# A four-layer graph network on one core: one table by feature for both directions of layer 1, and a layer 2 edge pass with rings of eight and weights three chunks behind

## Chip, core and metric

The kernel runs on one core of a Trainium2 chip. The metric is device time in microseconds of one execution. The kernel before takes 23324.85 us, the median of three runs (23309.7 to 23332.37).

## What is computed

12500 nodes with 32 features each, 400000 edges (src, dst), four layers on the same nodes; after each a residual sum and a layer norm. Layer 0 is attention: a softmax over the edges of each dst, and the weighted sum of the rows of src. The two layers that the change touches are, cut to what matters:

```python
# layer 1: both directions of every edge go through one MLP
flow_fwd = concat([x[dst], x[src], edge_attr]);  dest_fwd = dst
flow_bwd = concat([x[src], x[dst], edge_attr]);  dest_bwd = src
h = relu(concat([flow_fwd, flow_bwd]) @ Wf1 + bf1) @ Wf2 + bf2
flow_total = segment_sum(h, concat([dest_fwd, dest_bwd]))
out = relu(flow_total @ Wn1 + bn1) @ Wn2 + bn2
# layer 2: degree-1 spline convolution, 25 kernels of 32x32,
# four of them weighted by edge_attr_2 for each edge
msg_e = sum_s basis[e, s] * (x[one end of e] @ weight[idx[e, s]])
out = segment_mean(msg, other end) + x @ root_weight + bias
```

Layer 3 takes a segment mean of neighbours' rows and one matrix.

## The kernel before

Nodes lie in 98 blocks of 128 (`NB`, `P`); a table by node is [128, 98, width]. The edges are sorted and padded into 944 chunks (`CHX`) of 512 edges, 128 partitions by `TPC` = 4, each chunk with all its dst (or, in the other order, all its src) in one block. A pass over the edges runs over 944 chunks. The helper `staggered` (L1980) writes each engine's loop: it takes stages with lags, and in slot t it issues stage(t - lag) in the order in which they are listed; its loop body holds `ring` chunks (`RING` = 4, `DEEP` = 8), and buffers with an index `r` are rings of that many. Engines meet by semaphores only; between stages `clear_semaphores` (L71) and a barrier of all engines stand, so that stages don't overlap.

- **Layer 0**: `memset(acc)` at L585 in a block ahead of the gathering pass; the attention pass sums into `sums_T` by feature ([33, 98, 128]) with `add_by_feature` (L132); `by_node_again` (L136) turns it with 98 matmuls into `acc`. The layer 1 node block (L1069 on) divides `acc` by its last column (L1111 to L1118), takes the layer norm, clears `acc` (L1122) and makes `flow_parts`.
- **Layer 1 edge pass** (L1349 to L1494), rings of four. POOL gathers the rows of `flow_src`; PE turns the record (L1439), multiplies it by `w_c` (L1445), adds the node parts by a one-hot (L1451); DVE adds the gathered rows (L1485), ACT takes the relu into `H`, whose last column is one (L1422); PE sums the forward half: `on` (one-hots, 128 columns) is loaded, `H` (65 columns) streams (L1461); DVE adds the result to block b of `acc` (L130, 128x65). SP stores the backward half in `flow_back`. PE's order in a slot: flows (lag 1), turn_rec (0), sum_up (2). Before its loop DVE fills `w_c` and `H` with memsets. A block of one instruction then copies `acc[:, :, 64]`, the degrees by dst (L1501).
- **Backward pass**: `collect_by_feature` (L1284) gathers `flow_back` by src and sums into `back_T` [65, 98, 128]; it begins with a memset of that table on DVE (L1330). Its matmul (L1322) loads rows of 65 columns and streams one-hots of 128.
- **Layer 1 node stage** (L1528 on): PE takes the degrees by src out of `back_T` with 98 matmuls of one column (L1557); in 14 steps it turns seven blocks of `acc` (L1048), DVE adds `back_T` (L1599), PE multiplies by Wf2 (L1571), Wn1 (L1578), Wn2 (L1585).
- **Layer 2 edge pass** (L1615 to L1812), rings of four. SP loads the record and the stored one-hots. POOL makes `place` and `apart`, ACT `hat` from it. PE reads the node rows (L1757: twelve matmuls into `ps_g`); DVE multiplies them by `hat` into `U` and `U_last` (L1781, L1784); PE turns them (L1744, L1746); ACT copies them to `U_lo`, `U_hi` (L1711, L1712; two buffers each); PE multiplies by the weights (L1733, L1735: 16 matmul instructions, since each of f32 is issued as two); DVE weighs and adds up (L1789, L1796, L1801, L1808); ACT issues the store. The orders in a slot: PE by_weights (lag 2), turn_U (1), read_nodes (0); DVE add_fours (3), spread_low (0), message (3), weigh (2), add_pairs (2); ACT store (4), hats (0), keep_UT (1). `keep_UT` of chunk c waits for the weighing of c-2 and the turn of c, by_weights of chunk c for `keep_UT` of c, read_nodes of c for `U` of c-1.
- `by_node_again` brings the spline sums back into `acc`; the layer 2 node stage reads it (L1869).

## Time and profile before

| | |
|---|---|
| median of three runs | 23324.85 us |
| the profiled execution | 23319.64 us |
| its span | 23317.9 us |
| PE busy | 18866.5 us, 81% |
| DVE busy | 15263.8 us, 65% |
| POOL busy | 10555.8 us, 45% |
| ACT busy | 6205.9 us, 27% |
| mean granted clock of TensorE | 0.798 of 2.4 GHz |
| DMA | 2163 MB, 93 GB/s over the span |

Busy shares are averages over sixteen stages with barriers between them, so a stage has to be looked at by itself. PE is the column of matmuls, PEld that of weight loads, which run beside matmuls. The clock has two levels, 1.2 and 2.4 GHz (0.50 and 1.00 in the rows). The lines marked "issue" are times in which an engine waited for nothing that the profile shows.

### The profile page before, as it was taken

How to read it: one execution, taken by the hardware profiler on the slowest of the kernel's cores; microseconds unless marked ns; L12 is line 12 of the kernel's file. 1: busy time of each engine (PE TensorE's matmuls, PEld its weight loads, DVE VectorE, ACT ScalarE, POOL GpSimd, SP SyncE). 2: the span in 40 equal slices, each digit the busy share in tenths (PEclk: the TensorE clock that was granted, in tenths of full speed). 3: DMA queues.
4: the chain of work that ended last, by engine and by line, in shares of the span. 5: the costliest groups of instructions: out<-in, count | busy, mean ns of one | idle time of the engine just before them, and what ended most of it. 6: DMA issues, size and time to landing. Idle time of an engine off the chain costs nothing. (4 is left out here: it accounts for less than half of the span.)

```text
span 23317.9 us, 674776 instructions
## 1 busy us (share of the span) xinstructions
PE 18866.5 (81%) x173936; PEld 16079.9 (69%) x173937; DVE 15263.8 (65%) x37526; ACT 6205.9 (27%) x21497; POOL 10555.8 (45%) x12591
## 2 busy tenths in 40 slices
PE   9888888778877779988899998778888887778533
PEld 9777777756667767767677776668888885555322
DVE  7666666655578888865555556646666666656665
ACT  0111111122235532224433331113333331124211
POOL 0677777744444456610033336722222227720375
PEclk9555555555579999989999999979999999965555
DMA  2011111022244454444477774322222221122223
GB/s 114 24 26 26 26 26 26 24 62 64 64 104 133 133 123 125 126 105 183 183 228 228 228 225 119 102 49 68 68 68 68 68 68 47 49 49 83 75 70 57
DMA packets 2158237, 2162.98 MB, mean 93 GB/s; under 512 B 365594, under 2 KB 1863514, under 8 KB 2150490
## 3 DMA queue, kind: packets, MB, share of 16 engines
q1 hardware_dynamic: 1634906, 1330.94, 18.5%
q0 software_dynamic: 387328, 769.26, 14.3%
q10 hardware_dynamic: 135936, 61.93, 0.9%
q8 instruction: 37, 0.61, 0.0%
q14 instruction: 30, 0.25, 0.0%
HBM read 1330.55 MB, written 830.18 MB: 93 GB/s over the span
## 5 line engine op out<-in xcount | busy, mean ns | idle before, releaser
L447 POOL DMA_INDIRECT edges_a<-rec_s,slot x3136 | 3048.1, 972 | 1576.0 <-issue 1537.2
L1400 POOL DMA_INDIRECT rows<-flow_src,idx x944 | 891.5, 944 | 3095.3 <-ACT idx L1410 3076.8
L1733 PE MATMUL ps_v<-w_lo,U_lo 128*128 128x160 f32 x7552 | 1741.6, 312 | 573.6 <-ACT U_hi L1712 573.6
L499 PE MATMUL ps_l<-places,onT_s 98*128 98x98 f32 x6272 | 1927.3, 452 | 0.0
L1237 POOL DMA_INDIRECT rows_xd<-x_src,idx_xd x944 | 1007.1, 1067 | 1626.4 <-ACT idx_xd L1247 1415.2
L499 PEld LDWEIGHTS ps_l<-places,onT_s 98*128 98x128 f32 x6272 | 1718.3, 335 | 33.2 <-issue 0.2
L1733 PEld LDWEIGHTS ps_v<-w_lo,U_lo 128*128 128x128 f32 x7552 | 1204.5, 190 | 670.1 <-ACT U_hi L1712 670.1
L1735 PE MATMUL ps_v<-w_hi,U_hi 128*128 128x160 f32 x7552 | 1643.2, 299 | 0.0
L1781 DVE TENSOR_TENSOR U<-hat,ps_g 128x512 f32<-128x512 f32 x944 | 648.7, 687 | 1213.0 <-PE ps_g L1757 1210.9
L818 PE MATMUL ps_s_sa<-ident,rows_sa 128*128 128x128 f32 x7552 | 1137.5, 296 | 375.2 <-DVE s_max L869 301.4
L646 POOL DMA_INDIRECT rec_sb<-edges_a,idx_sb x944 | 889.5, 942 | 1112.4 <-ACT src_rel L660 728.9
L1686 POOL TENSOR_TENSOR apart<-place,knots 128x40 f32<-128x40 f32 x944 | 239.7, 254 | 2523.7 <-DVE msg L1808 2523.3
L775 POOL DMA_INDIRECT rows_sa<-s_src_rows,idx_sa x944 | 889.6, 942 | 1010.6 <-DVE idx_sa L608 569.7
L546 DVE TENSOR_TENSOR picked<-ps_l,on_src_s 128x392 f32<-128x392 f32 x784 | 443.8, 566 | 1338.7 <-PE ps_l L501 1338.7
L1485 DVE TENSOR_TENSOR pre<-ps_h,rows 128x512 f32<-128x512 f32 x944 | 652.5, 691 | 996.9 <-PE ps_h L1451 975.5
L818 PEld LDWEIGHTS ps_s_sa<-ident,rows_sa 128*128 128x128 f32 x7552 | 958.6, 198 | 448.9 <-DVE s_max L869 314.7
L927 POOL DMA_INDIRECT rows_e<-s_src_rows,idx_e x944 | 1021.1, 1082 | 532.2 <-issue 353.3
L1322 PE MATMUL ps_s_pb<-on_pb,rows_pb 128*32 128x128 f32 x7552 | 960.7, 273 | 343.5 <-DMA rows_pb<-spline_msgs,idx_pb 284.1
L1735 PEld LDWEIGHTS ps_v<-w_hi,U_hi 128*128 128x128 f32 x7552 | 1231.5, 190 | 0.0
L1322 PE MATMUL ps_s_fb<-on_fb,rows_fb 128*65 128x128 f32 x7552 | 980.9, 276 | 297.2 <-DMA rows_fb<-flow_back,idx_fb 237.4
L1260 PE MATMUL ps_s_xd<-rows_xd,on_xd 128*128 128x96 bf16 x3776 | 461.3, 273 | 898.5 <-DMA rows_xd<-x_src,idx_xd 839.3
L967 PE MATMUL ps_s_e<-on_e,H_e 128*33 128x128 f32 x7552 | 1018.6, 279 | 159.2 <-DVE sums_T L134 122.1
(281 smaller groups left out, 50455.7 us busy)
## 6 DMA issues: line engine op xcount, KB each, us to landing
flow_src<-rows_fs SPq DMA_DIRECT2D x944, 256.0 KB
onT<-dst_one_hots SPq DMA_DIRECT2D x1888, 128.0 KB
flow_back<-H SPq DMA_DIRECT2D x944, 130.0 KB
dst_one_hots<-onT_sa SPq DMA_DIRECT2D x944, 128.0 KB
onT_e<-dst_one_hots SPq DMA_DIRECT2D x944, 128.0 KB
rec<-edges_a SPq DMA_DIRECT2D x1888, 64.0 KB
x_src<-rows_xs SPq DMA_DIRECT2D x944, 96.0 KB
s_src_rows<-rows_sb SPq DMA_DIRECT2D x944, 66.0 KB
```

Of the source, the lines that this page charges most:

```text
L447: pool.indirect_dma_start(rows_a, bass.IndirectOffsetOnAxis(ap=slot[:, r, j:j + 1], axis=0), rec[:, r, j, :], None).then_inc(scattered[r], 16)
L499: pe.matmul(ps_l[r % 2][:, j * NB:(j + 1) * NB], onT[:, r % RING, j * P:(j + 1) * P], before, start=True, stop=False)
L646: pool.indirect_dma_start(rec[:, r].rearrange("p j w -> p (j w)"), None, edges_a, bass.IndirectOffsetOnAxis(ap=idx[:, r, :], axis=0)).then ...
L775: pool.indirect_dma_start(rows[:, r].rearrange("p j w -> p (j w)"), None, s_src_rows, bass.IndirectOffsetOnAxis(ap=idx[:, r, :], axis=0)). ...
L818: last = pe.matmul(ps_s[r % 2][:, j * P:(j + 1) * P], rows[:, r, j, D:D + 1].to_broadcast([P, P]), ident[:], start=True, stop=True)
L927: pool.indirect_dma_start(rows[:, r].rearrange("p j w -> p (j w)"), None, s_src_rows, bass.IndirectOffsetOnAxis(ap=idx[:, r, :], axis=0)). ...
L967: last = pe.matmul(ps_s[r % 2][0:D + 1, 0:P], H[:, r % RING, j, :], on[:, r, j, :], start=j == 0, stop=j == TPC - 1)
L1237: pool.indirect_dma_start(rows[:, r].rearrange("p j w -> p (j w)"), None, source, bass.IndirectOffsetOnAxis(ap=idx[:, r, :], axis=0)).then ...
L1322: last = pe.matmul(ps_s[r % 2][0:width, 0:P], rows[:, r, j, :], on[:, r, j, :], start=j == 0, stop=j == TPC - 1)
L1400: pool.indirect_dma_start(rows[:, r, :], None, flow_src, bass.IndirectOffsetOnAxis(ap=idx[:, r, :], axis=0)).then_inc(rows_in[r], 16)
L1733: pe.matmul(o, U_lo[:, r % 2, j * P:(j + 1) * P], w_lo[:].rearrange("k a o -> k (a o)"), start=True, stop=False)
L1735: last = pe.matmul(o, U_hi[:, r % 2, :], w_hi[:, j, :, :].rearrange("k a o -> k (a o)"), start=False, stop=True)
```

## The change

Layer 1: `acc` and the helper that adds to it are gone. One table `flow_sums` [65, 98, 128] is cleared at the start of the layer 1 edge pass; its forward sums are made by feature (H loaded, one-hots streaming, output 65x128) and added there; the degrees by dst are taken out of it by PE; the backward pass adds to the same table without clearing it; the node stage multiplies it directly, without turns, and gets the degrees by src as a difference. Layer 0's division gets a block of its own, and the spline sums a table of their own. Layer 2: the rings of the edge pass grow from four to eight, and the lags move: PE's by_weights from 2 to 3, DVE's weigh and add_pairs from 2 to 3, add_fours and message from 3 to 4, ACT's store from 4 to 6. `U_lo`, `U_hi`, `V` and the PSUM tiles keep two buffers.

```diff
-        def add_to_block(b, width, sums):
-            a = acc[:, bass.ds(b, 1), 0:width].rearrange("p o f -> p (o f)")
-            return nc.vector.tensor_tensor(a, a, sums, ALU.add)
...
-        def by_node_again(name, sums, width):
+        def by_node_again(name, sums, width, out):
...
-                            act.copy(acc[:, k * GB:(k + 1) * GB, 0:width],
+                            act.copy(out[:, k * GB:(k + 1) * GB, :],
...
-        by_node_again("k0", sums_T, SW)
+        with ExitStack() as ctx:
+            sums = sbuf(ctx, "sums_n", [P, NB, SW])
+            by_node_again("k0", sums_T, SW, sums)
+            step = sem(ctx, "k0_step")
+            with nc.Block() as block:
...
+                    dve.tensor_scalar(sums[:, :, D], sums[:, :, D], 1e-30, None, ALU.max).then_inc(step, 1)
+                    dve.wait_ge(step, 1)
+                    dve.reciprocal(sums[:, :, D], sums[:, :, D]).then_inc(step, 1)
+                    dve.wait_ge(step, 2)
+                    dve.tensor_tensor(sums[:, :, 0:D], sums[:, :, 0:D], sums[:, :, D:].to_broadcast([P, NB, D]),
+                                      ALU.mult).then_inc(step, 1)
+                    dve.wait_ge(step, 3)
+                    dve.tensor_tensor(X[:], X[:], sums[:, :, 0:D], ALU.add)
+        clear_semaphores()
...
+        flows = top.enter_context(ExitStack())
+        flow_sums = sbuf(flows, "flow_sums", [HW, NB, P])
...
-                    dve.tensor_scalar(small[:, 0, :], acc[:, :, D], 1e-30, None, ALU.max).then_inc(step, 1)
...
-                    dve.tensor_tensor(tmp[:], acc[:, :, 0:D], small[:, 1, :].unsqueeze(2).to_broadcast([P, NB, D]),
...
-                    dve.tensor_tensor(X[:], X[:], tmp[:], ALU.add).then_inc(step, 1)
...
-                    layernorm_dve(dve, tmp[:], small, step, 4, root_ok, root_from)
+                    layernorm_dve(dve, tmp[:], small, step, 0, root_ok, root_from)
                     dve.sem_inc(x_ok, 1)
-                    dve.memset(acc[:], 0.0)
...
-                        dve.memset(sums[:], 0.0)
+                        if fresh:
+                            dve.memset(sums[:], 0.0)
...
-                            last = pe.matmul(ps_s[r % 2][:, 0:HW], on[:, r, j, :], H[:, r, 0, j, :],
+                            last = pe.matmul(ps_s[r % 2][0:HW, 0:P], H[:, r, 0, j, :], on[:, r, j, :],
...
                     dve.memset(H[:], 1.0).then_inc(ones_ok, 1)
+                    dve.memset(flow_sums[:], 0.0)
...
-                        add_to_block(block_of(dve, r), HW, ps_s[r % 2][:, 0:HW]).then_inc(added, 1)
+                        add_by_feature(flow_sums, block_of(dve, r), ps_s[r % 2][0:HW, 0:P]).then_inc(added, 1)
...
+        def degrees(pe, out):
+
+            for b in range(NB):
+                last = pe.matmul(out[:, b:b + 1], flow_sums[FH:HW, b, :], ident[FH:HW, FH:HW], start=True, stop=True)
+            return last
+
         with ExitStack() as ctx:
+            ps_d = psum(ctx, "ps_deg_dst", 512)
+            deg_ok = sem(ctx, "deg_ok")
             with nc.Block() as block:
+                @block.tensor
+                def _(pe):
+                    degrees(pe, ps_d).then_inc(deg_ok, 1)
+
                 @block.vector
                 def _(dve):
-                    dve.tensor_copy(deg_dst[:], acc[:, :, FH])
-
-        backward = top.enter_context(ExitStack())
-        back_T = sbuf(backward, "back_T", [HW, NB, P])
-        collect_by_feature("fb", flow_back, idx_ba, src_rel, blk_b, HW, back_T)
+                    dve.wait_ge(deg_ok, 1)
+                    dve.tensor_copy(deg_dst[:], ps_d[:, 0:NB])
+        clear_semaphores()
+
+        collect_by_feature("fb", flow_back, idx_ba, src_rel, blk_b, HW, flow_sums, False)
 
...
-                    for b in range(NB):
-                        last = pe.matmul(ps_d[:, b:b + 1], back_T[FH:HW, b, :], ident[FH:HW, FH:HW], start=True, stop=True)
-                    last.then_inc(deg_ok, 1)
+                    degrees(pe, ps_d).then_inc(deg_ok, 1)
...
-                    for k in range(NS + 3):
-                        if k < NS:
-                            if k >= 1:
-                                pe.wait_ge(hT_ok, k)
-                            turn(pe, ps_t, acc[:, k * GB:(k + 1) * GB, :], HW).then_inc(t_ok, 1)
-                        if 1 <= k < NS + 1:
-                            pe.wait_ge(hT_ok, k)
+                    for k in range(1, NS + 3):
+                        if k < NS + 1:
                             if k >= 2:
                                 pe.wait_ge(fT_ok, k - 1)
+                            h = flow_sums[:, (k - 1) * GB:k * GB, :].rearrange("f q n -> f (q n)")
                             for a, z in halves:
-                                last = pe.matmul(ps_f[0:FH, a:z], w_f2[:], hT[:, (k - 1) % 2, a:z], start=True, stop=True)
+                                last = pe.matmul(ps_f[0:FH, a:z], w_f2[:], h[:, a:z], start=True, stop=True)
                             last.then_inc(f_ok, 1)
...
-                    dve.tensor_copy(deg_src[:], ps_d[:, 0:NB])
-                    for k in range(NS + 3):
-                        if k < NS:
-                            dve.wait_ge(t_ok, k + 1)
-                            if k >= 2:
-                                dve.wait_ge(f_ok, k - 1)
-                            dve.tensor_tensor(hT[:, k % 2, :], ps_t[0:HW, 0:GB * P], back_T[:, k * GB:(k + 1) * GB, :]
-                                              .rearrange("f q n -> f (q n)"), ALU.add).then_inc(hT_ok, 1)
-                        if k >= 3:
-                            dve.wait_ge(m_ok, k - 2)
-                            xb = X[:, (k - 3) * GB:(k - 2) * GB, :]
-                            dve.tensor_tensor(xb, xb, ps_m[:, 0:GB * D].rearrange("p (q f) -> p q f", f=D),
-                                              ALU.add).then_inc(x_ok, 1)
+                    dve.tensor_tensor(deg_src[:], ps_d[:, 0:NB], deg_dst[:], ALU.subtract)
+                    for k in range(NS):
+                        dve.wait_ge(m_ok, k + 1)
+                        xb = X[:, k * GB:(k + 1) * GB, :]
+                        dve.tensor_tensor(xb, xb, ps_m[:, 0:GB * D].rearrange("p (q f) -> p q f", f=D),
+                                          ALU.add).then_inc(x_ok, 1)
...
-            rec = sbuf(ctx, "rec_2", [P, RING, TPC, REC])
+            rec = sbuf(ctx, "rec_2", [P, DEEP, TPC, REC])
...
-            place = sbuf(ctx, "place", [P, RING, TPC, 2])
-            apart = sbuf(ctx, "apart", [P, RING, TPC * 2, KS])
-            hat = sbuf(ctx, "hat", [P, RING, TPC, 2, KS])
+            place = sbuf(ctx, "place", [P, DEEP, TPC, 2])
+            apart = sbuf(ctx, "apart", [P, DEEP, TPC * 2, KS])
...
-            msg = sbuf(ctx, "msg", [P, RING, TPC, D])
+            msg = sbuf(ctx, "msg", [P, DEEP, TPC, D])
...
-            rec_in, onT_in, kept = (sems(ctx, n) for n in ("p_rec", "p_onTin", "p_kept"))
+            rec_in, onT_in, kept = (sems(ctx, n, DEEP) for n in ("p_rec", "p_onTin", "p_kept"))
...
-                        if reused(c):
-                            sp.wait_ge(got, c - RING + 1)
+                        if reused(c, DEEP):
...
                             went_on(sp, sp_went_on)
-                            sp.wait_ge(apart_ok, c - RING + 1)
+                            sp.wait_ge(apart_ok, c - DEEP + 1)
...
-                    staggered(act, (4, store), (0, hats), (1, keep_UT), chunks=CHX)
...
+                    staggered(act, (6, store), (0, hats), (1, keep_UT), chunks=CHX, ring=DEEP)
...
-                    staggered(pe, (2, by_weights), (1, turn_U), (0, read_nodes), chunks=CHX)
+                    staggered(pe, (3, by_weights), (1, turn_U), (0, read_nodes), chunks=CHX, ring=DEEP)
...
-                    staggered(dve, (3, add_fours), (0, spread_low), (3, message), (2, weigh), (2, add_pairs), chunks=CHX)
+                    staggered(dve, (4, add_fours), (0, spread_low), (4, message), (3, weigh), (3, add_pairs), chunks=CHX, ring=DEEP)
...
-            by_node_again("k2", msgs_T, D)
+            by_node_again("k2", msgs_T, D, spline_sums)
...
-                    dve.tensor_tensor(tmp[:], acc[:, :, 0:D], small[:, 1, :].unsqueeze(2).to_broadcast([P, NB, D]),
+                    dve.tensor_tensor(tmp[:], spline_sums[:], small[:, 1, :].unsqueeze(2).to_broadcast([P, NB, D]),
```

The lines left out carry the same edits on (the other waits of the layer 2 pass with `DEEP` in the place of `RING`, `ring=DEEP` for the loops of SP, POOL and ACT too, names of semaphores and tiles).

## Rows read from the trace of the kernel before

**Rows 1.** Windows by stage. Columns: stretch, us; busy us (instructions) of PE, PEld, DVE, ACT, POOL; granted clock; DMA share; GB/s

```profile
10270.00:11620.00 1350.00, 1162.66 (x15015) 952.67 (x15014) 705.15 (x940) 607.33 (x1880) 0.00 (x0) 1.00 0.47 183
11620.00:14093.00 2473.00, 2445.76 (x21712) 1879.30 (x21712) 1385.45 (x2833) 921.85 (x2832) 891.54 (x944) 1.00 0.79 226
14093.00:15372.00 1279.00, 980.91 (x7552) 807.33 (x7552) 870.13 (x1890) 180.00 (x944) 959.75 (x944) 0.99 0.42 98
15372.00:15600.00 228.00, 196.37 (x602) 123.26 (x602) 49.07 (x43) 26.88 (x29) 0.14 (x1) 0.50 0.02 5
15600.00:19285.00 3685.00, 3097.52 (x31152) 2989.83 (x31152) 2401.89 (x5668) 1244.34 (x3781) 857.64 (x2832) 1.00 0.23 67
```

**Rows 2.** Waits in the layer 2 edge pass, 15700 to 19200 us.

```profile
PE ps_v L1733 <- ACT U_hi L1712: 547.2, 901, 0.6
```

**Rows 3.** Timeline, one chunk of the layer 2 edge pass. Columns: start us, length us, engine, line.

```profile
17000.29 0.27 ACT L1712 COPY U_hi<-ps_hi 128x128 f32<-128x128 f32 x1
...
17000.61 0.54 PE L1733 MATMUL ps_v<-w_lo,U_lo 128*128 128x160 f32 x2 [0.61 <-ACT U_hi L1712]
...
17002.76 0.49 PEld L1744 LDWEIGHTS ps_lo<-ident,U 128*128 128x128 f32 x4
...
17003.44 0.45 PE L1757 MATMUL ps_g<-X_parts,onT 128*128 x12
17003.69 0.58 ACT L1711 COPY U_lo<-ps_lo 128x512 f32<-128x512 f32 x1 [1.24 <-PE ps_hi L1746]
17004.04 0.69 DVE L1781 TENSOR_TENSOR U<-hat,ps_g 128x512 f32<-128x512 f32 x1 [1.28 <-PE ps_g L1757]
...
17004.65 0.28 DVE L1784 TENSOR_TENSOR U_last<-hat,ps_g 128x128 f32<-128x128 f32 x1
```

**Rows 4.** Lines of the whole run, the reads of node rows. Columns: count, busy us, mean ns.

```profile
L1757 PE MATMUL ps_g<-X_parts,onT 128*128 x11328 | 429.2, 176 | 35.8 <-DVE X_parts L182 35.8
```

**Rows 5.** Timeline, PE in the layer 1 edge pass.

```profile
12802.51 0.97 PEld L1461 LDWEIGHTS ps_s<-H,on 128*128 128x128 f32 x8
...
12803.40 0.30 PEld L1445 LDWEIGHTS ps_h<-w_c,recT 128*128 128x128 f32 x2
```

**Rows 6.** Timeline, PE in the backward pass, four chunks without a gap.

```profile
14121.57 3.52 PEld L1322 LDWEIGHTS ps_s_fb<-on_fb,rows_fb 128*65 128x65 f32 x32 [1.72 <-DMA rows_fb<-flow_back,idx_fb]
```

**Rows 7.** Waits in the layer 1 edge pass, 11700 to 14000 us.

```profile
PEld ps_t L1439 <- DMA rec<-edges_a: 32.0, 93, 4.0
```

**Rows 8.** Timeline, end of the backward pass and the degrees behind it.

```profile
15369.62 0.28 DVE L134 TENSOR_TENSOR back_T<-back_T,ps_s_fb 65x128 f32 x1 [0.95 <-PE ps_s_fb L1322]
...
15372.95 41.33 PE L1557 MATMUL ps_deg<-ident,back_T 1*128 1x1 f32 x196 [3.55 <-PEq L74]
```

**Rows 9.** Timeline, start of the backward pass.

```profile
14094.88 13.36 POOL L1299 DMA_INDIRECT rows_fb<-flow_back,idx_fb  x1 [13.01 <-ACT idx_fb L1309]
14096.37 10.51 DVE L1330 MEMSET back_T<- 65x12544 f32 x1 [2.94 <-issue]
...
14110.20 7.33 PE L1322 MATMUL ps_s_fb<-on_fb,rows_fb 128*65 128x128 f32 x48 [18.90 <-DMA rows_fb<-flow_back,idx_fb]
```

**Rows 10.** Timeline, start of the layer 1 edge pass.

```profile
11622.05 0.94 POOL L1400 DMA_INDIRECT rows<-flow_src,idx  x1 [1527.06 <-ACT idx L1410]
...
11630.10 0.69 DVE L1485 TENSOR_TENSOR pre<-ps_h,rows 128x512 f32<-128x512 f32 x1 [8.04 <-PE ps_h L1451]
```

**Rows 11.** Timeline, layer 1 node stage, with turns and at its end without.

```profile
15485.14 1.40 PEld L1048 LDWEIGHTS ps_t<-ident,acc 128*65 128x65 f32 x7
...
15496.17 1.40 PEld L1048 LDWEIGHTS ps_t<-ident,acc 128*65 128x65 f32 x7
...
15542.01 3.25 PE L1571 MATMUL ps_f<-hT,w_f 65*64 65x512 f32 x4
...
15551.49 3.25 PE L1571 MATMUL ps_f<-hT,w_f 65*64 65x512 f32 x4
```

**Rows 12.** Timeline, ahead of the gathering pass of layer 0.

```profile
4646.60 5.37 DVE L585 MEMSET acc<- 128x6370 f32 x1 [1.28 <-issue]
```

More of the change, by code:

```diff
@@ L98, in build @@
         X = sbuf(top, "X", [P, NB, D])
-        acc = sbuf(top, "acc", [P, NB, HW])
         node_id = sbuf(top, "node_id", [P, NB])
@@ L1049, in turn, with _ @@
             return last
-        by_node_again("k0", sums_T, SW)
+        with ExitStack() as ctx:
[3 more added lines that the diff above has]
+            with nc.Block() as block:
+                @block.vector
+                def _(dve):
+                    dve.tensor_scalar(sums[:, :, D], sums[:, :, D], 1e-30, None, ALU.max).then_inc(step, 1)
[7 more added lines that the diff above has]
+        clear_semaphores()
         weighted.close()
@@ L1109, in _ @@
                     dve.memset(xT[D:D + 1, :, :], 1.0).then_inc(one_ok, 1)
-                    dve.tensor_scalar(small[:, 0, :], acc[:, :, D], 1e-30, None, ALU.max).then_inc(step, 1)
-                    dve.wait_ge(step, 1)
-                    dve.reciprocal(small[:, 1, :], small[:, 0, :]).then_inc(step, 1)
-                    dve.wait_ge(step, 2)
-                    dve.tensor_tensor(tmp[:], acc[:, :, 0:D], small[:, 1, :].unsqueeze(2).to_broadcast([P, NB, D]),
-                                      ALU.mult).then_inc(step, 1)
-                    dve.wait_ge(step, 3)
-                    dve.tensor_tensor(X[:], X[:], tmp[:], ALU.add).then_inc(step, 1)
-                    dve.wait_ge(step, 4)
-                    layernorm_dve(dve, tmp[:], small, step, 4, root_ok, root_from)
+                    layernorm_dve(dve, tmp[:], small, step, 0, root_ok, root_from)
                     dve.sem_inc(x_ok, 1)
-                    dve.memset(acc[:], 0.0)
                     for k in range(NS):
@@ L1522, in build @@
             deg_ok = sem(ctx, "n1_deg")
-            names = ("n1_step", "n1_rf", "n1_ro", "n1_w", "n1_t", "n1_hT", "n1_f", "n1_fT",
+            names = ("n1_step", "n1_rf", "n1_ro", "n1_w", "n1_f", "n1_fT",
                      "n1_z", "n1_zT", "n1_m", "n1_x", "n1_one")
-            step, root_from, root_ok, w_in, t_ok, hT_ok, f_ok, fT_ok, z_ok, zT_ok, m_ok, x_ok, \
+            step, root_from, root_ok, w_in, f_ok, fT_ok, z_ok, zT_ok, m_ok, x_ok, \
                 one_ok = (sem(ctx, n) for n in names)
@@ L1664, in load @@
                         sp.dma_start(onT[:, r, :], dst_one_hots[c]).then_inc(onT_in[r], 16)
-                    staggered(sp, (0, load), chunks=CHX)
+                    staggered(sp, (0, load), chunks=CHX, ring=DEEP)
                 @block.gpsimd
@@ L1674, in places @@
                     def places(c, u, r):
[L1675 removed]
+                        pool.wait_ge(rec_in[r], came(u, 1, DEEP))
                         went_on(pool, pool_went_on)
@@ L1689, in places @@
                                            ALU.subtract).then_inc(apart_ok, 1)
-                    staggered(pool, (0, places), chunks=CHX)
+                    staggered(pool, (0, places), chunks=CHX, ring=DEEP)
                 @block.scalar
@@ L1695, in _ @@
                     act.wait_ge(knots_ok, 2)
-                    for r in range(RING):
+                    for r in range(DEEP):
                         act.sem_inc(kept[r], 16)
@@ L1716, in store @@
                         act.dma_start(msg_chunks[c], msg[:, r].rearrange("p j f -> p (j f)")).then_inc(kept[r], 16)
-                    staggered(act, (4, store), (0, hats), (1, keep_UT), chunks=CHX)
-                    for r in range(RING):
-                        act.wait_ge(kept[r], 16 * (CHX // RING + 1))
+                    staggered(act, (6, store), (0, hats), (1, keep_UT), chunks=CHX, ring=DEEP)
+                    for r in range(DEEP):
+                        act.wait_ge(kept[r], 16 * (CHX // DEEP + 1))
                 @block.tensor
@@ L1884, in build @@
         clear_semaphores()
+        spline.close()
         layer3 = top.enter_context(ExitStack())
```

21 lines of the change are left out of this document (11 added, 10 removed).

## The prediction

> **What bounds the kernel now.** I read the windows by stage first: where does the time lie, and which engine is full there? The chain that ended last names only the last instructions and says nothing of a program cut into barriers. The change touches four stages [rows 1]: the layer 1 edge pass (2473 us, PE busy 2446), the backward pass behind it (1279 us), the node stage (228 us at a granted clock of 0.50) and the layer 2 edge pass (3685 us, PE busy 3098). Times of stages add up, because a barrier ends each of them; within one, only its fullest engine or its closed loop of waits counts.
>
> In the layer 2 pass PE is busy for 84% and no other engine for over 65% [rows 1]. The waits show the rest: 901 times PE stops for the copies of the turned U, 547 us in all, 0.607 us each [rows 2]. The timeline shows why. In one chunk's slot (3.89 us) PE weighs chunk c-2 (from 17000.61), turns U of chunk c-1 (17002.76) and reads the node rows of chunk c (17003.44 to 17003.89). ACT copies the turned U from 17003.69 on in 0.58 and 0.27 us, and the next weighing, which is of just this chunk, waits for them [rows 3]. So a copy that follows the turn has only the reads, 0.45 us, to hide behind. In the layer 1 pass the picture is the other one: PE is full (99%).
>
> **The layer 2 pass, part by part.** "Weights three chunks behind" lets PE weigh chunk c-3 at that place. Its U was copied a slot earlier, so the 0.61 us go. What is late next? I went round the loop. The turn of chunk c-1 needs U and U_last: they end about 1.0 us after the reads (17004.93 against 17003.89 [rows 3]), while the weighing ahead of the turn takes 2.15 us (17000.61 to 17002.76). The copies end 1.1 to 1.2 us after the turn, and the next turn is a slot later. DVE does 3.89 - 1.28 = 2.61 us of work in a slot [rows 3], with some 0.15 us from the last read to U: 2.76. ACT has 1244 us / 944 = 1.32 us, POOL 0.91 us [rows 1]. All are below PE's own work, so PE becomes the bound.
>
> PE's own work: the last of twelve reads begins at 17003.44 + (0.45 - 0.176) = 17003.71, with 0.176 us the length of a single read [rows 4]; the next weighing can begin when its 128 columns are loaded, which takes about 0.11 us (0.89 / 8 [rows 5]). So a slot is 3.71 - 0.61 + 0.11 = **3.21 us** instead of 3.89: 0.68 x 944 = **-642 us**. The bounds: only the recorded idle time goes (0.607 x 944 = -573), or the load is hidden too and the next matmul follows the last read after 0.025 us (3.13 us a slot, -715). Can PE be fed that fast? The emitting pass ahead of layer 1 handed it 30,029 loads and matmuls in 1350 us, 0.045 us each [rows 1]; 66 in a slot are 2.97 us. It can.
>
> The rings of eight I cost at nothing, and give nothing for them: no transfer is among the waits of PE or DVE here, POOL and ACT have over half of a slot free. What queues behind the store on ACT (hats and copies) has that slack too. One more chunk in flight makes the tail some 2 us longer; edits of one slot out of 944 I leave out.
>
> **The layer 1 pass.** The sum now has H (65 columns) loaded and the one-hots (128 columns) streaming; before it was the reverse. One would expect nothing, or a gain, since the heavier load goes. Eight loads of 128 columns now take 12803.40 - 12802.51 = 0.89 us, 0.111 each [rows 5], with 65-column streams under them. Streams of 128 columns with 65-column loads under them run at 3.52 / 32 = 0.110 us [rows 6]. So a sum is bound by its load before and by its stream after, and these cost the same. But the last stream, which had 65 columns and overlapped the next stage's load, now has 128: up to 0.11 x 63/128 = 0.055 us more in a slot, on an engine that is the bound. Bounds: -0.01 (0.89 becomes 0.88) to +0.055 us, -10 to +52 us in 944 chunks; I take the middle, 0.025 x 944 = **+24 us**. The small waits of PE for records (32 us in 93 times [rows 7]) can only swallow a part of it. The wider add on DVE is 0.28 us ([rows 8], the same shape) and hides: DVE is busy for 56%.
>
> **The small stages.** The degrees by destination are no longer a column that DVE copies; PE reads them out of the table in a block of its own. The same 98 little matmuls take 41.33 us behind the backward pass [rows 8], at half clock, and nothing lies beside them. Changing a block costs 15372.95 - 15369.90 = 3.05 us there, and one such change was there before: 41.3 plus 0 to 3, I take **+43 us**.
>
> The backward pass drops a memset. Its first gather was issued at 14094.88 and took 13.36 us, while DVE filled the table for 10.51 us from 14096.37 to 14106.88; PE began at 14110.20, 1.96 us after the gather's end [rows 9]. A gather issued freely takes 0.94 us [rows 10]: **-12 us** (0 if something else holds the start). That a DMA issued by POOL stands still while DVE works is what the Trainium skill says under "SBUF — State Buffer", "SBUF: two separate sides": DVE in a two-port mode, or with two SBUF operands against a reading POOL op, holds the shared ports for a whole instruction, and descriptors can't be written. A memset stands in neither of its cases, and by them the gather would not have been held and this term and the next were 0; the row speaks for the lock.
>
> The same memset now stands at the start of the layer 1 pass, behind the one of H, when POOL issues its first gather (11622.05 [rows 10]). It ends near 11631.4; plus 0.94 and 1.96 us the rows land at 11634.3 instead of before 11630.10, when DVE added them: **+4 us** (0 to 10.5).
>
> The node stage loses fourteen groups of turns and their adds. With turns its step is 15496.17 - 15485.14 = 11.03 us, without (its last full step) 15551.49 - 15542.01 = 9.48 [rows 11]: 14 x 1.55 = **-22 us**. The memset of acc ahead of layer 0's passes was alone on DVE, 5.37 us [rows 12]: **-5** (or 0 where the weights land later). The one in layer 1's first node stage hid behind PE: 0. The division taken out of that stage is the same four operations in a block of its own: **+2** for the block's change (0 to 3).
>
> **Sum** against the profiled execution, 23319.6 us (span 23317.9): -642 + 24 + 43 - 12 + 4 - 22 - 5 + 2 = -608, so 22712. The median of the three runs is 5 us above that execution: **22717 us**. All bounds at their best ends give about -725, at their worst -485: 22600 to 22840.
>
> **Rivals.**
> (1) DVE sets the new period. POOL's operations now run four chunks ahead, and if they collide with DVE's adds so that its 2.76 us grow by a quarter to 3.5, the pass gives 0.39 x 944 = 368 us and the total is 22717 + 274 = 22991. Against it: 0.45 us of slack, and POOL still starts its subtraction on DVE's message. 0.06.
> (2) A stall at each loop turn. PE's loop body doubles to 8 x 66 = 528 loads and matmuls, and 944 chunks give 117 turns back. If each costs PE one transfer from memory, for which 1.96 us is the nearest row (gather to first matmul [rows 9]), that is 229 us: 22946. Against it: the passes with eight chunks in a body show no such gap, though their bodies are shorter. 0.04. The Trainium skill, "Runtime: NRT & Kernel Launch", "Instruction fetch mechanics", has this as a rule: a taken branch whose target isn't in the two pages of 256 instructions at hand forces a fetch. By it this rival would be the likeliest case; no stall of layer 1's loops shows it.
> (3) **Slower.** The same place and mechanism, but the body's pages come one after another: three trips, 5.9 us a turn. It decides from 608 / 117 = 5.2 us a turn on; three trips cost 688 us and give 22717 + 688 = 23405. 0.02.
> (4) The backward pass keeps the low clock in which the degrees now leave PE. Its eight streams a chunk would be 8 x 41.33 / 196 = 1.69 us against 1279 / 944 = 1.355: +316, 23033. Against it: it already begins low after 19 us of idleness (48 matmuls in 7.33 us where 48 x 0.110 would be 5.3) and then runs at 0.99 [rows 1, 9]. 0.03.
> (5) The lag does nothing, since the copies turn out to wait for the weighing: the 642 us stay, 23359. Against it: the copy of chunk c needs the weighing of c-2, which stands ahead of the turn. 0.03.
>
> **How the numbers follow.** The forecast holds 0.82. Range: its own bounds, cut a little at both ends, 22620 to 22830; more than that isn't needed for 8 in 10. A change of 0.2% (47 us) is about what a measurement can tell from none. Faster by more: the forecast and rivals 1, 2 and 4, 0.95; within it rival 5 (+34 us), 0.03; slower rival 3, 0.02.
>
> **What the profile after would show.** PE's wait for U_hi gone, the layer 2 pass at 3.0 to 3.05 ms with PE at 98% or more and DVE's idle time ahead of U down from 1.28 to about 0.6 us; the layer 1 pass at 2480 to 2520 us; 196 tiny matmuls twice, 41 us each time at 0.50; the first gather of the backward pass under 1.5 us and the one of the layer 1 pass near 10. I would be wrong if PE waited anew in layer 2 (for U_last, for hats, or for nothing that the profile shows every eight chunks), or if the layer 1 pass became shorter.

## The result and the profile after

The changed kernel takes **22594.51 us** (median of 4 runs, 22583.13 to 22611.42) against 23321.94 us before (4 runs): ratio 0.9689, 95% interval 0.9674 to 0.9704, so 727 us less. The forecast was 22717 with a range of 22620 to 22830: the sign and the mechanism in layer 2 came out as said, the time is 122 us lower than forecast, and it lies 25 us below the range.

The windows by stage of the changed kernel (the edge pass of layer 1, the backward pass, the node stage, the edge pass of layer 2; columns as in [rows 1], whose stretches they answer):

```profile
11632.00:14084.00 2452.00, 2420.33 (x21671) 1850.62 (x21672) 1453.28 (x2829) 921.76 (x2829) 906.83 (x944) 1.00 0.80 228
14135.00:15409.00 1274.00, 984.51 (x7532) 811.09 (x7533) 848.68 (x1885) 179.90 (x944) 962.70 (x944) 0.99 0.41 99
15409.00:15625.00 216.00, 177.58 (x527) 107.77 (x525) 38.24 (x34) 26.90 (x29) 0.14 (x1) 0.52 0.04 9
15625.00:18568.00 2943.00, 2935.93 (x31152) 2924.68 (x31152) 2399.36 (x5665) 1171.18 (x3776) 863.40 (x2832) 1.00 0.30 84
```

Nearly all of the gain is in the last line: the pass of layer 2 fell from 3685 to 2943 us, with the same 31152 matmuls, and PE is now busy for 2936 of 2943 us. The waits of that pass (15700 to 18500 us) no longer name `U_hi` ([rows 2] had 547 us of it), and PE isn't among those who wait:

```profile
POOL apart L1686 <- DVE msg L1808: 1709.1, 902, 2.0
ACT U_lo L1711 <- PE ps_hi L1746: 1622.7, 901, 1.9
DVE U L1781 <- PE ps_g L1757: 449.5, 901, 0.6
POOL place L1681 <- POOL place L1677: 172.0, 901, 0.2
```

One slot of it in the timeline, to lay beside [rows 3] (start us, length us, engine, line):

```profile
16999.88 0.46 PE L1757 MATMUL ps_g<-X_parts,onT 128*128 x12
...
17000.17 0.30 PEld L1733 LDWEIGHTS ps_v<-w_lo,U_lo 128*128 128x128 f32 x2
17000.19 0.52 PE L1733 MATMUL ps_v<-w_lo,U_lo 128*128 128x160 f32 x2
...
17000.54 0.43 PE L1735 MATMUL ps_v<-w_hi,U_hi 128*128 128x160 f32 x2
...
17000.82 0.43 PE L1733 MATMUL ps_v<-w_lo,U_lo 128*128 128x160 f32 x2
...
17002.45 0.60 PE L1744 MATMUL ps_lo<-ident,U 128*128 128x128 f32 x4
...
17002.99 0.46 PE L1757 MATMUL ps_g<-X_parts,onT 128*128 x12
17003.25 0.59 ACT L1711 COPY U_lo<-ps_lo 128x512 f32<-128x512 f32 x1 [1.82 <-PE ps_hi L1746]
17003.27 0.30 PEld L1733 LDWEIGHTS ps_v<-w_lo,U_lo 128*128 128x128 f32 x2
17003.30 0.38 PE L1733 MATMUL ps_v<-w_lo,U_lo 128*128 128x160 f32 x1
```

From 17000.19 to 17003.30 it is 3.11 us a slot (3.107 over all 944), where 3.21 was forecast. Look at the first weighing: its weight load is recorded from 17000.17, its matmul from 17000.19, and it takes 0.35 us to the next group (17000.54) where the later ones take 0.27. But for 0.02 us the weight load stands inside the first matmul's own record, not ahead of it. In the kernel before, where nothing could hide that load, the same step took 0.38 us (17000.61 in [rows 3] to this line):

```profile
17000.99 0.43 PE L1735 MATMUL ps_v<-w_hi,U_hi 128*128 128x160 f32 x2
```

This is the place where the forecast erred; it comes back below.

The two ends of the layer 1 pass. At its start (timeline; the first and the last line answer to [rows 10]), the cleared table and the first gather run side by side:

```profile
11635.38 13.31 POOL L1402 DMA_INDIRECT rows<-flow_src,idx  x1 [1526.46 <-ACT idx L1412]
...
11648.99 0.95 POOL L1402 DMA_INDIRECT rows<-flow_src,idx  x1 [0.30 <-issue]
```
```profile
11632.46 1.79 DVE L1472 MEMSET H<- 128x2080 f32 x1 [0.38 <-issue]
11636.81 10.51 DVE L1473 MEMSET flow_sums<- 65x12544 f32 x1 [2.56 <-issue]
...
11651.18 0.69 DVE L1488 TENSOR_TENSOR pre<-ps_h,rows 128x512 f32<-128x512 f32 x1 [2.72 <-DMA rows<-flow_src,idx]
```

Behind its end stands the new block with the degrees, and then the backward pass, whose first gather is free now (1.10 us, [rows 9] had 13.36):

```profile
14091.84 41.94 PE L1503 MATMUL ps_deg_dst<-ident,flow_sums 1*128 1x1 f32 x196 [2.06 <-PEq L74]
14133.82 0.26 DVE L1517 COPY deg_dst<-ps_deg_dst 128x98 f32<-128x98 f32 x1 [43.53 <-PE ps_deg_dst L1503]
...
14135.92 1.10 POOL L1300 DMA_INDIRECT rows_fb<-flow_back,idx_fb  x1 [56.53 <-ACT idx_fb L1310]
```

Where the time went, from the first and last records of each stretch in both traces:

| stretch | before | after | difference | forecast |
|---|---|---|---|---|
| layer 2, first to last of PE | 3672 | 2938 | -734 | -642 |
| layer 1 pass, first to last sum | 2457.7 | 2436.7 | -21 | +24 |
| layer 1 pass, first turn to first sum | 7.5 | 14.9 | +7 | +4 |
| last sum to first matmul of the backward pass | 19.2 | 49.4 | +30 | +43 - 12 |
| backward pass | 1258.9 | 1273.5 | +15 | 0 |
| backward pass to first read of layer 2 | 237.8 | 216.1 | -22 | -22 |
| ahead of layer 0's gathering pass | 64.8 | 61.1 | -4 | -5 |

The rows add up to -729 us, while the two profiled executions lie 709 apart (spans 23317.9 and 22609.0). The other 20 lie in stages whose code the change leaves or only moves, 16 of them ahead of layer 1; a second profiled execution of the changed kernel (the base of experiment 4) reached layer 1's pass 23 us earlier than this one, so this is no more than two executions of one kernel differ by.

### The profile page after: what moved, and what is told of

It is laid out like the page before. It is cut to its first block and busy times, and to the rows that moved or that the text cites. A ratio compares the mean times of both kernels' runs of the same rounds, so it can differ in the third digit from the quotient of the medians.

```text
span 22609.0 us, 673722 instructions
## 1 busy us (share of the span) xinstructions
PE 18726.0 (83%) x174034; PEld 16031.5 (71%) x174035; DVE 15296.9 (68%) x37510; ACT 6135.0 (27%) x21497; POOL 10585.4 (47%) x12591
## 3 DMA queue, kind: packets, MB, share of 16 engines
q1 hardware_dynamic: 1634906, 1330.94, 19.2%
## 5 line engine op out<-in xcount | busy, mean ns | idle before, releaser
L1323 PEld LDWEIGHTS ps_s_pb<-on_pb,rows_pb 128*32 128x32 f32 x7552 | 761.2, 109 | 550.8 <-issue 212.0
L165 DVE TENSOR_SCALAR onT_fs<-ps_i_fs,node_id 128x512 bf16<-128x512 f32 x944 | 709.0, 751 | 645.4 <-PE ps_i_fs L159 645.4
```

The source lines that it names most:

```text
L1323: last = pe.matmul(ps_s[r % 2][0:width, 0:P], rows[:, r, j, :], on[:, r, j, :], start=j == 0, stop=j == TPC - 1)
```

## The experiments

The theory after the result: **a step of TensorE lasts as long as the longer of its own stream and the weight load of the step behind it.** A load is hidden by the stream ahead of it; only what sticks out is paid, and it shows in the record of the matmul that needed it. (TensorE is PE in the rows. A stream is a matmul's moving operand running through it; a step is the time from one matmul's start to the next one's.)

**1. Each half alone.** Edit: the kernel before with the new layer 2 pass; and the changed kernel with the old one.

> The kernel before with the changed layer 2 edge pass alone (rings of eight, weighing three chunks behind); all else stays. Theory, a step of TensorE lasts as long as the longer of its own stream and the weight load of the step behind it, and the wait for the copies is gone: a slot of 3.107 us, the pass 2938 us in place of 3672, so 23322 - 734 = 22588 us (22565 to 22610). By the sum of the prediction (a slot of 3.21, with 0.11 us for a weight load of its own): 23322 - 642 = 22680 us. If the gain in layer 2 needed something of the rest of the change: above 22620 us.

Measured: 22609.86 us against 23331.16 (ratio 0.9691, 0.9675 to 0.9707), -721 us. The slot is 3.108 us and the window as in the changed kernel:

```profile
15612.00:18555.00 2943.00, 2936.08 (x31152) 2925.00 (x31152) 2396.76 (x5663) 1177.07 (x3776) 869.95 (x2832) 1.00 0.30 84
```

The layer 2 pass needs nothing of the rest and carries the whole gain.

> The changed kernel with the layer 2 edge pass of before, so the one table by feature, the degrees by TensorE and the smaller parts alone. Theory of step = longer of stream and next load: the last stream of the sum, now 128 columns wide, covers the load behind it, so the layer 1 edge pass gets shorter by 22 us where 24 more were forecast; with +7 at its start, +31 for the degrees block, -22 for the node stage and -4 ahead of layer 0's passes: about -10 us, 23312 us (23290 to 23340). By the prediction's terms: +34, 23356 us. The layer 2 slot stays at 3.89 us.

Measured: 23379.3 us, ratio 1.0021 (1.0012 to 1.0031): +48 us, more than either forecast. But the trace puts 42 of them where nothing was changed. The stage of layer 3 that emits the rows by source (windows; the kernel before, then this one) has the same instructions, each as long as before (0.75 us on VectorE, 0.48 on ScalarE), but a longer period, 1.227 us a chunk in place of 1.182:

```profile
20734.00:21850.00 1116.00, 915.08 (x7548) 637.42 (x7548) 708.13 (x944) 450.45 (x943) 0.00 (x0) 0.50 0.26 83
```
```profile
20745.00:21900.00 1155.00, 950.08 (x7527) 635.95 (x7525) 705.94 (x941) 449.38 (x940) 0.00 (x0) 0.50 0.26 80
```

The copy on ScalarE shows where: of every four chunks, the length of the loop body, one takes 1.65 us in place of 1.43. In the changed kernel this stage takes 1118 us as before, so the 42 us belong to this mixture of the two, not to the change; their cause stays open. Up to the first read of layer 2 this kernel is 14 us later than the one before, 7 of it in the backward pass. The layer 1 sums took 2443 us in place of 2458: shorter, as by the theory, though less than the 22 us.

**2. Rings of eight with the old lags.** Edit, on the kernel before with the new layer 2 pass:

```diff
-  staggered(act, (6, store), (0, hats), (1, keep_UT), chunks=CHX, ring=DEEP)
+  staggered(act, (4, store), (0, hats), (1, keep_UT), chunks=CHX, ring=DEEP)
-  staggered(pe, (3, by_weights), (1, turn_U), (0, read_nodes), chunks=CHX, ring=DEEP)
+  staggered(pe, (2, by_weights), (1, turn_U), (0, read_nodes), chunks=CHX, ring=DEEP)
```
(and DVE's stages at 3, 0, 3, 2, 2 as before.)

> The kernel before with rings of eight and a loop body of eight chunks in the layer 2 edge pass, with the old lags (weighing two chunks behind). Theory that the lag alone removes the wait: the slot stays 3.89 us and the time 23322 us (within 25). Rival, a longer loop body stalls once a turn (1.96 us, 117 turns): 23551 us. Rival, the rings gave the gain because loads or stores came late with four: about 22590 us.

Measured: 23339.37 us, ratio 1.0005 (0.9996 to 1.0015), slot 3.888 us, and the wait is back, 407 us in 670 times between 15900 and 18500 us (406 in the kernel before, same window):

```profile
PE ps_v L1733 <- ACT U_hi L1712: 406.9, 670, 0.6
```

So the lag is what gains, and the rings alone give nothing; whether the new lags would also run in rings of four was not tried. A loop body of 528 loads and matmuls costs nothing here: from first to last matmul the pass took 3673 us, as before. The rule of the Trainium skill ("Runtime: NRT & Kernel Launch", "Instruction fetch mechanics"), by which a taken branch to a target outside the current two pages of 256 instructions stalls for a fetch, does not show: at the price that the forecast gave it the run would have been 229 us longer. The same section of the Trainium skill gives TensorE room for 2048 instructions, though, so the body may have fitted; this run can't tell whether the rule is wrong or doesn't reach this case. And the largest of layer 1's loops, which the forecast named against this rival, holds 4 x 46 = 184 loads and matmuls, fewer than two such pages.

**3. The narrow reads spread among the weighings.** Edit, on the changed kernel, with both stages cut into four parts of one tile each:

```diff
-  staggered(pe, (3, by_weights), (1, turn_U), (0, read_nodes), chunks=CHX, ring=DEEP)
+  staggered(pe, (3, by_weights(0)), (3, by_weights(1)), (0, read_nodes(0)), (3, by_weights(2)),
+            (0, read_nodes(1)), (3, by_weights(3)), (0, read_nodes(2)), (1, turn_U), (0, read_nodes(3)),
+            chunks=CHX, ring=DEEP)
```

> The changed kernel with the twelve narrow matmuls that read the nodes put in four groups of three between the weighings of layer 2, in place of one group behind the turns. Nothing is added or removed. Theory of step = longer of stream and next load: a slot is now 16 x 0.136 + 5 x 0.109 + 11 x 0.026 + 0.109 = 3.12 us (3.107 measured); in four groups the reads cost 4 x (2 x 0.026 + 0.109) = 0.64 us in place of 0.395, since each group is followed by a float32 load that a narrow stream cannot cover: a slot of 3.36 us, +235 us, 22830 us (22780 to 22880). Rival, loads run ahead of the streams by more than one step, so that the narrow matmuls fill the slack of the weighing (16 x 0.027 = 0.43 us): a slot of 2.8 to 3.0, 22310 to 22500 us. Rival, the order changes nothing: 22595 us.

Measured: 23186.45 us, ratio 0.9942 (0.9925 to 0.9958): 592 us more than the changed kernel where 235 were expected, slot 3.70 us (median). The first of the four groups alone costs 0.56 us, with 0.24 us of idle time that the profile puts down to issue; the three others cost 0.17 each. Its place in the timeline:

```profile
17003.91 0.43 PE L1736 MATMUL ps_v<-w_hi,U_hi 128*128 128x160 f32 x2
17004.36 0.45 PE L1761 MATMUL ps_g<-X_parts,onT 128*128 x3
17004.66 0.52 PE L1734 MATMUL ps_v<-w_lo,U_lo 128*128 128x160 f32 x2
```

The first stands where `U_last` of the chunk before isn't made yet (VectorE works on it from 17003.92 to 17004.20, and the read's load starts at 17004.35), and there is one `ps_g`. To part the two, the same order with two `ps_g`:

```diff
-  ps_g = psum(ctx, "ps_g2", 512)
+  ps_g = [psum(ctx, f"ps_g2{k}", 512) for k in range(2)]
-      if not isinstance(c, int) or c >= 1:
-          pe.wait_ge(U_ok, c * 2)
+      if not isinstance(c, int) or c >= 2:
+          pe.wait_ge(U_ok, c * 2 - 2)
```

> The kernel with the reads of layer 2 in four groups, with two buffers for what they write (ps_g), so that the first group need not wait for VectorE. With one buffer a slot took 3.70 us; the three later groups cost 0.17 us each (0.161 by the rule) and the first 0.56. Theory, the first group's 0.39 us more was the wait for the multiplication of the chunk before: a slot of 3.36 us, 22830 us (22800 to 22870). Rival, it was the issue of the register loads and waits between two groups of matmuls: slot 3.6 to 3.7, 23150 us.

Measured: 22818.34 us, ratio 0.9777 (0.9761 to 0.9794), slot 3.318 us. Most of the 592 us, 0.38 us a slot or 361, was a wait for VectorE, of which the profile named some 200 us "issue"; what is left, 0.211 us a slot, is the price of the order. Its timeline shows where it lies:

```profile
17000.83 0.43 PE L1736 MATMUL ps_v<-w_hi,U_hi 128*128 128x160 f32 x2
17001.10 0.23 PE L1761 MATMUL ps_g<-X_parts,onT 128*128 x3
17001.18 0.52 PE L1734 MATMUL ps_v<-w_lo,U_lo 128*128 128x160 f32 x2
17001.54 0.43 PE L1736 MATMUL ps_v<-w_hi,U_hi 128*128 128x160 f32 x2
17001.81 0.23 PE L1761 MATMUL ps_g<-X_parts,onT 128*128 x3
17001.89 0.52 PE L1734 MATMUL ps_v<-w_lo,U_lo 128*128 128x160 f32 x2
```

The three reads step by 0.08 us in all, as in one group (12 in 0.31). But each weighing behind them takes 0.36 us to the next line in place of 0.27. By the single records the first step is 219 ns and the others 136: 83 ns stick out behind a read's 25, so a load takes some 108 ns. The Trainium skill ("TensorE: Matmul & The Clock Gate", "LDWEIGHTS (loading the stationary operand)") gives columns / 1.2 ns, 107 for 128: the row agrees. Two more such places and one of 34 ns (143 in place of 109, a turn behind reads) are 2 x 83 + 34 = 200 ns of the 211; the first read of each of the three further groups steps by 28 ns in place of 25, which makes 209. Had loads run ahead further than one step, the reads would have filled the weighing's slack and the kernel been faster.

**4. Reads ahead of the turns.** A turn behind reads loses 34 ns, a weighing 83. Edit, on the changed kernel:

```diff
-  staggered(pe, (3, by_weights), (1, turn_U), (0, read_nodes), chunks=CHX, ring=DEEP)
+  staggered(pe, (3, by_weights), (0, read_nodes), (1, turn_U), chunks=CHX, ring=DEEP)
```

> The changed kernel with the slot of layer 2 on TensorE in the order weighing, reads, turns, in place of weighing, turns, reads. Behind the narrow reads (25 ns each) then stands a turn, whose load they left 34 ns short in the kernel with the reads apart (143 in place of 109 ns), and not a weighing, which they leave 83 ns short (219 in place of 136 ns); the weighing stands behind a turn. Theory of step = longer of stream and next load: 49 ns less a slot (3.058 in place of 3.107 us), 944 slots, -46 us against the changed kernel, 22550 us. Rival, the 83 ns belong to the start of a weighing (its wait, its first use of a buffer) and not to what stands ahead: 3.107 us or, with the 34 ns besides, 3.14 us: 22595 to 22630 us.

> The changed kernel once more, unchanged, on the chip of the two kernels beside it, so that they have a base: 0.969 of the kernel before, as measured first (22595 against 23322 us).

Measured on one chip: 22536.6 us, ratio 0.9668 (0.9655 to 0.9681), the changed kernel beside it 22575.21 us, 0.9687 (0.9673 to 0.9700): 39 us less by the medians, about the width of the intervals, but the slot decides: 3.060 us in place of 3.107, 45 us in 944. In its timeline the weighing behind the turn begins at its full pace, 0.28 us to the next line:

```profile
17001.14 0.45 PE L1757 MATMUL ps_g<-X_parts,onT 128*128 x12
17001.44 0.64 PE L1744 MATMUL ps_lo<-ident,U 128*128 128x128 f32 x4
17001.92 0.27 PE L1746 MATMUL ps_hi<-ident,U_last 128*128 128x128 f32 x1
17002.02 0.44 PE L1733 MATMUL ps_v<-w_lo,U_lo 128*128 128x160 f32 x2
17002.30 0.43 PE L1735 MATMUL ps_v<-w_hi,U_hi 128*128 128x160 f32 x2
```

**5. The same rule in layer 1, which failed as I used it.** Edit: one tile of the sum ahead of the turn of the records.

```diff
-  staggered(pe, (1, flows), (0, turn_rec), (2, sum_up), chunks=CHX)
+  staggered(pe, (1, flows), (2, sum_first), (0, turn_rec), (2, sum_rest), chunks=CHX)
```

> The changed kernel with TensorE's order in the layer 1 edge pass as reads, first pair of the sum, turn of the records, rest of the sum. The load behind the narrow reads is then one of 65 columns (H) in place of 128 (rec). Theory of step = longer of stream and next load: 0.05 us less a slot, -50 us, 22545 us (22530 to 22570), if the copy of the turned record is still in time: 0.77 us from the turn to its use in place of 0.99. Rival, the exposed load costs the same whatever its width, or the step's price is issue: 22595 us. Rival, the copy comes late: above 22600 us.

Measured: 22606.04 us, ratio 0.9685 (0.9669 to 0.9701): no gain. There was next to nothing to win: the reads here stream 128 columns (56 ns a step), and a turn's load sticks out of them by no more than 7 ns (116 in place of 109), as its load is a short one (34 + 25 = 59 ns by experiment 3, 7 + 56 = 63 here, not 108). And the copy of the turned record came late (timeline of this kernel):

```profile
12802.17 0.27 PE L1441 MATMUL ps_t<-ident,rec 128*128 128x128 f32 x1
...
12802.48 0.27 ACT L1417 COPY recT<-ps_t 128x128 f32<-128x128 f32 x1 [0.99 <-PE ps_t L1441]
...
12802.87 0.30 PEld L1447 LDWEIGHTS ps_h<-w_c,recT 128*128 128x128 f32 x2
12802.93 1.06 PE L1447 MATMUL ps_h<-w_c,recT 128*128 128x512 f32 x2
```

The load that needs the copy starts 0.06 us ahead of its matmul, in the changed kernel 0.11 (12802.86 and 12802.97). That matmul's first step grew from 432 to 468 ns. The median slot became 2.553 us in place of 2.520, which is 31 us in 944 slots. Yet from the first to the last sum the pass took 2431 us in place of 2437: TensorE waited 31 us less for records (waits from 11700 to 14000 us; the changed kernel, then this one). Most likely the slower slot gave the loads more time, and this hid the price of the late copy:

```profile
PEld ps_t L1441 <- DMA rec<-edges_a: 33.2, 103, 1.6
PE ps_t L1441 <- DMA rec<-edges_a: 11.0, 35, 1.4
```
```profile
PEld ps_t L1441 <- DMA rec<-edges_a: 9.5, 26, 1.1
PE ps_t L1441 <- DMA rec<-edges_a: 3.5, 6, 0.9
```

**6. Ring of eight for the records of layer 1.** Edit: `rec_1` with eight buffers, loads of records and one-hots as two stages.

```diff
-  staggered(sp, (0, load), (3, store), chunks=CHX)
+  staggered(sp, (0, load_rec), (4, load_onT), (7, store), chunks=CHX, ring=DEEP)
-  staggered(pe, (1, flows), (0, turn_rec), (2, sum_up), chunks=CHX)
+  staggered(pe, (1, flows), (0, turn_rec), (2, sum_up), chunks=CHX, ring=DEEP)
```

> The changed kernel with a ring of eight in place of four for the records of the layer 1 edge pass alone. TensorE waited 44 us for records (rec) between 11700 and 14000 us in the changed kernel, mean slot 2.594 us, median 2.520. Theory, the records are asked for too late: the waits go and the pass gets shorter by 35 to 65 us, 22545 us. [...]

Measured: 22564.61 us, ratio 0.9667 (0.9651 to 0.9684), about 50 us less than the changed kernel. By the trace the pass is 53 us shorter, 2384 in place of 2437 from first to last sum. The wait for `rec` is gone from the list and came back nowhere else (TensorE waits 2.6 us for one-hots, VectorE 2.9 for the gathered rows where it was 2.5), the mean slot falls from 2.594 to 2.538 us, and PE is busy for 2383 of 2394 us:

```profile
11632.00:14026.00 2394.00, 2383.32 (x21676) 1840.58 (x21677) 1450.67 (x2827) 921.31 (x2826) 904.44 (x944) 1.00 0.82 233
```

**7. The degrees as rows.** Edit:

```diff
-  for b in range(NB):
-      last = pe.matmul(out[:, b:b + 1], flow_sums[FH:HW, b, :], ident[FH:HW, FH:HW], start=True, stop=True)
+  sp.dma_start(rows_of[k:k + 1], flow_sums[FH:HW, :, :]).then_inc(signal, 16)
+  sp.dma_start(deg_rows[:], rows_of[k]).then_inc(deg_in, 16)
+  pe.matmul(ps_d[:, 0:NB], deg_rows[:], ident[0:NB, 0:NB], start=True, stop=True)
```

> The changed kernel, with the 98 narrow matmuls of each degrees block (about 41 us each in [rows 8]) replaced: the last row of the table goes to memory and comes back as 98 rows of 128, and one matmul turns it; the second time beside the node stage. Theory, each block lies on the path in full (+30 us from the end of layer 1 to the first matmul of the backward pass): the first block costs some 5 to 8 us in place of 43, the second nothing: 22595 - 75 = 22520 us (22500 to 22545). Rival, transfers of a single partition are slow and both stand on the path: 22560 us or more.

Measured: 22532.85 us, ratio 0.9650 (0.9634 to 0.9666), about 90 us less by the ratios. By the trace it is 73: from the last sum to the backward pass 13.1 us in place of 49.4, and to layer 2 179.0 in place of 216.1. On PE's timeline both transfers and the matmul stand in 8 us:

```profile
14083.68 1.06 PE L1463 MATMUL ps_s<-on,H 128*65 128x128 f32 x8 [1.01 <-ACT H L1424]
14091.60 0.75 PE L1520 MATMUL ps_deg_dst<-ident,deg_rows 98*128 98x98 f32 x2 [6.86 <-DMA deg_rows<-degree_rows]
```

**8. Together**: experiments 4, 6 and 7, and the table cleared by GpSimd beside the first node stage.

```diff
+  @block.gpsimd
+  def _(pool):
+      pool.memset(flow_sums[:], 0.0)
-  dve.memset(flow_sums[:], 0.0)
```

> Four edits of the changed kernel together: the degrees by rows (-82 us measured against the base of its chip), the records of layer 1 in a ring of eight (-50), the order weighing, reads, turns in layer 2 (-46 expected) and the table cleared by GpSimd beside the first node stage in place of VectorE at the start of the layer 1 pass (-7, the size of that gap). Each acts on a stretch of its own, so they should add: 185 us less than the changed kernel, 22410 us, 0.961 of the kernel before. Rival, GpSimd's memset stretches VectorE's work in the node stage, or the parts overlap: above 22440 us.

Measured: **22396.79 us** (22382.28 to 22405.67), ratio 0.9608 (0.9595 to 0.9621), on the chip where the changed kernel took 22575.21: 178 us less. The two profiled executions on this chip lie 192 us apart. Of these the layer 1 sums are 57 (2379 us), the degrees 72, layer 2 44: 173 together. Another 19 lie in the backward pass, which none of the four edits touches (see below). The cleared table gave back most of what it gained: 6 us less at the start of the layer 1 pass, 4.7 more in the node stage, where one small operation of VectorE was held (timeline):

```profile
10149.44 4.90 DVE L1020 TENSOR_SCALAR small<-small 128x98 f32<-128x98 f32 x1
```

It took 0.21 us without GpSimd's memset, which here ran from 10143.72 to 10154.27, just where this operation ends.

## Why the prediction was right, and where it was wrong

- **The wait goes, and PE becomes the bound: right.** No wait for `U_hi`, PE at 99.8% of the pass, VectorE idle for 0.50 us ahead of U ("about 0.6"). The work of VectorE in a slot stays 2.6 us, so rival 1 did not come, nor did rivals 2 and 3 (experiment 2) or 5. The pass ran in 2.94 ms, below the 3.0 to 3.05 forecast, for the reason that follows.
- **The size of the slot: the step that failed.** "The next weighing can begin when its 128 columns are loaded, which takes about 0.11 us" added a load to 3.71 - 0.61. But 3.71 - 0.61 was counted from 17000.61, the start of the first weighing's record, and its weight load already lies inside that record, in both kernels: by the single records this first step is 240 ns in the kernel before and 219 in the changed one, where the other steps of the weighing are 136. So the load was counted twice: 0.10 us x 944 = 97 us (3.21 against 3.107). The bound "the load is hidden too", 3.13 us, was right as a number and wrong as a reason: the load is not hidden, 83 ns of it are paid, but in the matmul's own step. Experiments 3 and 4 show this price, by multiplying it and by moving it behind another neighbour.
- **The layer 1 sum: wrong sign, of the same cause.** "The last stream, which had 65 columns and overlapped the next stage's load, now has 128" took the longer stream as a cost. It is a cover. The single records show it: the first step of the matmul behind the sum fell from 484 to 432 ns, while the eight steps of the sum grew by 29 (59 + 7 x 112 = 843 became 8 x 109 = 872). The median slot went from 2.540 to 2.520 us, and the pass gave -21 us where +24 was forecast; the forecast had named a shorter layer 1 pass as a sign of being wrong. This term (45 us) and the layer 2 term (92 us by the table) together are 137 us, a little more than the 122 by which the forecast was off.
- **Degrees +43, first gather -12, node stage -22, ahead of layer 0 -5: right**, at +30 for the first two together, -22 and -4. Rival 4 did not come: the backward pass ran at 0.99 of the clock. It took 15 us longer than before (1273 in place of 1259); in experiment 7, without the little matmuls, it still took 1271 us, and in experiment 8 1258, while the changed kernel beside it took 1277. What causes that stays open.
- **The memset at the start of layer 1: +4 forecast, +7 measured.** The mechanism was right (the gather took 13.31 us beside it and ended 1.4 us after it); the row of the memset begins 2.56 us after the one of H ends, a gap that was left out of the sum. It is most likely part of the memset: VectorE has nothing to wait for, and such a gap is 0.38 us ahead of H (2080 elements a partition), 1.28 ahead of `acc` ([rows 12], 6370) and 2.56 here (12544), 0.21 ns more for each element. The gather, which is issued 1.4 us ahead of the row and takes 0.95 us when free, would else have been over before the memset began. No run tests this.
- The range was cut at its best end ("cut a little at both ends") to 22620 from 22600; the measured 22595 lies outside both.

## What to carry to other kernels

Find the closed loop first: a consumer one stage further behind removes a wait for a copy, if the rings have room for it, and what is left is the sum of the bound engine's own steps. Count such steps from start to start of single records and never add a weight load that stands inside one; then look for short streams ahead of long loads, because their order alone was worth 45 us here and cost 199 (0.211 x 944) the other way. A longer stream on the full engine can be free, or better than free, where it covers the load behind it.

## What the runs showed of the hardware beyond this

- Weight loads of 128 columns differ in length by their kind: 104 to 112 ns ahead of a float32 matmul (240 - 136 in the kernel before, 83 + 25 in experiment 3, 112 a step in the old sum), about 60 ahead of a turn by the identity (59 and 63), at most 25 for bf16 (12 narrow reads in 0.31 us). Only the first agrees with the columns / 1.2 of the section of the Trainium skill named in experiment 3.
- A large memset can hold the other engine of the pair VectorE and GpSimd: a gather of 0.95 us took 13.31 beside VectorE's memset of 10.51 us, and a VectorE operation of 0.21 us took 4.90 beside GpSimd's memset of 10.55 us, while VectorE's reduction right before it kept its 3.42 us. The section of the Trainium skill that the forecast weighed for this ("SBUF — State Buffer", "SBUF: two separate sides") has no memset among its cases. In the kernel before a gather stands beside a memset of 10.51 us in three places, and it takes 13.4 us in each; in the changed kernel it is 13.3 to 13.4 us in three places, and 1.10 us in the one where the memset went. So two such holds are left in the changed kernel, at the start of layer 0's last pass (8567 us) and of the spline sums (18574 us).
- "Issue" as the releaser of a weight load can hide a wait on another engine: the 200 us of it in experiment 3 (15700 to 18500 us) were gone with a second buffer.
- A loop whose code was not touched took 42 us more (1.227 in place of 1.182 us a chunk) in the second kernel of experiment 1, where one chunk of every four got longer, and in none of the twelve other profiled kernels. Its place in the program may be the cause; this was not tried.
- In the sort pass the granted clock was recorded as 0.50 in all the profiled executions but one, and there as 1.00, with the same time and the same busy PE (1000 to 4500 us; the kernel before, then the second kernel of experiment 1). This pass's time did not follow the recorded clock:

```profile
1000.00:4500.00 3500.00, 2924.01 (x20566) 2771.97 (x20565) 2315.63 (x5483) 527.32 (x1370) 2664.06 (x2743) 0.50 0.10 26
```
```profile
1000.00:4500.00 3500.00, 2922.05 (x20548) 2770.16 (x20549) 2313.72 (x5478) 526.57 (x1368) 2665.01 (x2739) 1.00 0.10 26
```
